# Graph attention with a softmax denominator from three terms or from two: an add of the last key tile on VectorE in place of a TensorE term

### What does this kernel compute?

```python
h = jnp.maximum(_layernorm(x), 0.0)
q, k, v = heads(h @ Wq + bq), heads(h @ Wk + bk), heads(h @ Wv + bv)
scores = jnp.einsum('bhqd,bhkd->bhqk', q, k) / math.sqrt(32)
scores = jnp.where(adj[:, None] == 0, -jnp.inf, scores)
attn = jax.nn.softmax(scores, axis=-1)        # its denominator: the sum over 1024 keys
o = jnp.einsum('bhqk,bhkd->bhqd', attn, v)
return x + merge(o) @ Wo + bo
```

### Which lines change?

The ring's key tile 7 is no term of its own any more. Two adds on VectorE, one for each pair of heads, put it onto GpSimd's sum B: one stands behind the mask of step 2 and one behind the mask of step 3 of the next sweep. Each waits for GpSimd's last add of its pair and for the exponential of its tile. The block of step 19 is p6, p7, dB in place of p6, dB, p7, d7, and dB waits for both adds. A mask that overwrites tile 7 in the ring waits for the add instead of for d7.

```diff
-BLOCKS = {8: ("p0", "p1", "p2"), 14: ("p3", "p4", "p5", "dA"), 19: ("p6", "dB", "p7", "d7")}
-TERMS = "AB7"
+BLOCKS = {8: ("p0", "p1", "p2"), 14: ("p3", "p4", "p5", "dA"), 19: ("p6", "p7", "dB")}
+TERMS = "AB"
 
 SUMMED = {1: 0, 2: 2, 3: 4, 5: 6, 6: 8}
 SUMS = 10
 SUMMED_AT = {"A": 6, "B": 10}
+
+ADD_LAST_TILE_AT = 18 - SWEEP
@@ denominators (TensorE)
                     pe.wait_ge(s["sum_done"], sums_before(V) + SUMMED_AT[term])
+                    if term == "B":
+                        pe.wait_ge(s["tile_added"], PAIRS * (V + 1))
@@ masked (VectorE)
                     if str(k) in terms_of(W):
                         dve.wait_ge(s["den_done"], terms_before(W) + terms_of(W).index(str(k)) + 1)
+                    elif k == QT - 1:
+                        dve.wait_ge(s["tile_added"], PAIRS * W + pair + 1)
                     else:
@@ new, VectorE
+            def add_last_tile(V, pair):
+
+                dve.wait_ge(s["sum_done"], sums_before(V) + SUMMED_AT["B"] - 1 + pair)
+                dve.wait_ge(s["prob_ready"], V * SWEEP + (QT - 1) * PAIRS + pair + 1)
+                nc.vector.tensor_tensor(acc[:, 1, pair, :], acc[:, 1, pair, :], ring[:, slot_of(V, QT - 1, pair), :], ALU.add)\
+                    .then_inc(s["tile_added"], 1)
@@ graph (VectorE)
                         masked(U, j, first and up == 0 and j < SWEEP)
+                        V = U * SWEEPS + j // SWEEP - 1
+                        if 0 <= V < LAST_SWEEP - 1 and ADD_LAST_TILE_AT <= j % SWEEP < ADD_LAST_TILE_AT + PAIRS:
+                            add_last_tile(V, j % SWEEP - ADD_LAST_TILE_AT)
```

More of the change, by code:

```diff
@@ L507, in fast_attention @@
                  "chunk_ready high_ready low_ready v_ready norms_ready squared score_ready score_masked prob_ready "
-                 "pv_done sum_done den_done ln_done rden_ready o_scaled o_hi_ready o_ready mask_ready x_stats x_mean ln_var rstd_ready shift_ready "
+                 "pv_done sum_done tile_added den_done ln_done rden_ready o_scaled o_hi_ready o_ready mask_ready x_stats x_mean ln_var rstd_ready shift_ready "
                  "x_normed x_biased y_ready part_added limits_ready limits_everywhere verdict_step")
```

### What does the profiler show before the change?

How to read it: one execution, slowest core, us unless ns; L and a number is a source line. 1 busy time by engine, 2 the same in 40 slices (tenths; PEclk the granted TensorE clock), 3 DMA queues, 4 the chain that set the end, 5 groups by cost and what they waited for, 6 DMA issues and landing times.

```text
span 1903.0 us, 35625 instructions
## 1 busy us (share of the span) xinstructions
PE 1839.6 (97%) x13856; PEld 780.3 (41%) x13856; DVE 1519.6 (80%) x1588; ACT 1495.4 (79%) x1772; POOL 1583.2 (83%) x701
## 2 busy tenths in 40 slices
PE   6889999999999999999999999999999999999987
PEld 4334434434444434444444444444444444344422
DVE  6788877888878887788878888788877788777775
ACT  5878896788967888679886888768887788977763
POOL 0988988888987989878898788988889889888864
PEclk9999999999999999999999999999999999999999
DMA  7423343423524335233442335424244334432211
GB/s 245 138 66 99 114 121 103 129 83 111 145 79 133 89 105 152 77 113 100 124 143 79 99 90 145 122 84 122 86 127 132 97 95 114 123 114 84 70 37 46
DMA packets 167772, 206.16 MB, mean 108 GB/s; under 512 B 18864, under 2 KB 117296, under 8 KB 167600
## 3 DMA queue, kind: packets, MB, share of 16 engines
q1 hardware_dynamic: 166736, 203.50, 37.0%
q10 hardware_dynamic: 864, 0.34, 0.1%
HBM read 153.43 MB, written 50.33 MB: 107 GB/s over the span
## 4 chain that ended last, share of the span: by engine, by line
PE 82%; DVE 9%; issue 5%; POOL 2%; ACT 1%; DMA 1%; SPq 0%; DVEq 0%; POOLq 0%; ACTq 0%
PE ps L777 22%; PE ps L764 21%; PE ps L732 15%; PE ps L814 8%; PE ps L746 8%; DVE ring L1087 7%; PE ps L739 7%; POOL acc L1311 2%; PE ps L787 1%; PE ps L728 1%; DVE stats L1122 1%; ACT ring L925 0%; DMA ring<-x 0%; PE ps L742 0%; ACT k_part L937 0%
## 5 line engine op out<-in xcount | busy, mean ns | idle before, releaser
L1087 DVE SCALAR_TENSOR_TENSOR ring<-mask,ps 128x1024 f32<-128x1024 uint8 x1024 | 1207.5, 1215 | 303.9 <-PE ps L764 285.9
L925 ACT ACTIVATE ring<-ring 128x1024 f32<-128x1024 f32 x1024 | 1071.0, 1053 | 322.6 <-DVE ring L1087 301.5
L1311 POOL TENSOR_TENSOR acc<-acc,ring 128x1024 f32<-128x1024 f32 x380 | 907.9, 2418 | 3.3 <-ACT ring L925 3.2
L1311 POOL TENSOR_TENSOR acc<-ring 128x1024 f32<-128x1024 f32 x252 | 602.2, 2410 | 275.0 <-ACT ring L925 274.8
L764 PE MATMUL ps<-q_stack,k_stack 128*128 128x512 f16 x2048 | 604.7, 382 | 35.9 <-DVE ring L1087 30.2
L777 PE MATMUL ps<-ring,v_sb 128*32 128x512 f32 x4096 | 492.6, 598 | 1.1 <-DVE o_raw L1141 1.1
L764 PEld LDWEIGHTS ps<-q_stack,k_stack 128*128 128x128 f16 x2048 | 161.3, 98 | 363.9 <-DVE ring L1087 145.9
L777 PEld LDWEIGHTS ps<-ring,v_sb 128*32 128x32 f32 x4096 | 113.6, 109 | 276.2 <-issue 245.3
L814 PE MATMUL ps<-acc,ones 128*32 128x512 f32 x1008 | 131.2, 592 | 0.0
L739 PE MATMUL ps<-wv_lo,hT_hi 128*128 128x128 f16 x1008 | 98.8, 219 | 0.0
L739 PE MATMUL ps<-wv_hi,hT_hi 128*128 128x128 f16 x1008 | 98.8, 219 | 0.0
(11 more groups left out here) (94 smaller groups left out, 1543.9 us busy)
## 6 DMA issues: line engine op xcount, KB each, us to landing
x_in<-x SPq DMA_DIRECT2D x172, 256.0 KB, 2.9
edges<-adjT SPq DMA_DIRECT2D x128, 256.0 KB, 3.9
q_stack<-q_parts SPq DMA_DIRECT2D x256, 128.0 KB, 3.2
k_stack<-k_parts SPq DMA_DIRECT2D x256, 128.0 KB, 3.4
q_parts<-q_part SPq DMA_DIRECT2D x128, 128.0 KB, 1.9
k_parts<-k_part SPq DMA_DIRECT2D x128, 128.0 KB, 1.9
out<-x_in SPq DMA_DIRECT2D x60, 256.0 KB, 2.0
ring<-x SPq DMA_DIRECT2D x4, 512.0 KB, 5.4
```

Source lines behind the costliest of these rows:

```text
L925: nc.scalar.activation(tile, tile, ACT.Exp, scale=SCALE / UP / UP).then_inc(s["prob_ready"], 1)
L1087: nc.vector.scalar_tensor_tensor(out=ring[:, slot_of(V, kt, pair), :].rearrange("p (a n) -> p a n", n=HALF), in0=mask[:, kt:kt + 1, half * ...
L1311: nc.gpsimd.tensor_tensor(acc[:, group, pair, :], first_of, ring[:, slot_of(V, kt, pair), :], ALU.add).then_inc(s["sum_done"], 1)
```

### How fast was the old version?

| what | before |
|---|---|
| time, median of 3 runs | 1906.38 us (1905.75 to 1909.68) |
| the profiled execution's span | 1903.0 us |
| TensorE matmul (PE) busy | 1839.6 us, 97% |
| VectorE (DVE) busy | 1519.6 us, 80% |
| ScalarE (ACT) busy | 1495.4 us, 79% |
| GpSimd (POOL) busy | 1583.2 us, 83% |
| granted TensorE clock | 0.9 or more of full speed in all 40 slices |
| chain that ended last | PE 82%, DVE 9%, issue 5%, POOL 2%, ACT 1%, DMA 1% |
| the same chain by line, top | L777 22%, L764 21%, L732 15%, L814 8%, L746 8%, DVE L1087 7%, L739 7% |

### What did the forecast say?

TensorE was taken to bound the kernel (82% of the chain), with the mask close in step 3. A net 0.13 us won in each of 62 sweeps, 8 us, gave 1898 us, 8 times in 10 between 1876 and 1921 us.

### Faster or slower?

Slower: a run takes 7.1% more time than it did.

| | before | after |
|---|---|---|
| time, median of 4 runs each, same chip | 1908.03 us | 2041.88 us |
| ratio, 95% interval | | 1.0714 [1.069, 1.0738] |
| the profiled execution's span | 1903.0 us | 2037.8 us |
| TensorE busy / VectorE busy | 1839.6 / 1519.6 us | 1844.8 / 1743.2 us |
| mean granted TensorE clock | 0.997 | 0.975 |

What follows compares the result with a forecast made beforehand.

Steps and rivals of the forecast that it cites:

- what the removed term is worth: Block d7 leaves TensorE's chain in 62 sweeps: 0.86 us each, at most 53 us can go.
- the serial path behind mask 2: Where the score product waits for mask 2: add, mask 3, add, dB in series, 4.5 us against 4.17.
- the length of an add: Each of 124 VectorE adds of 128x1024 was estimated at 1.2 to 1.3 us; no profile row had one.
- Its rival: Adds beside GpSimd take 1.5 us or more, most sweeps stall, about 1920 us; slower by over 0.2%: 0.33.
- VectorE's idle time would take the adds: In sweeps where mask 2 was early, adds fall into VectorE's idle time; most of 0.86 us is won.
- two of four sweeps: Of four sweeps followed, two win 0.5 to 0.86 us, one is about even and one loses.
- a net of 0.13 us won for each sweep: Gain taken for each of 62 sweeps after losses and give-back: 62 x 0.13 = 8 us.
- this give-back: Part of the gain is taken back where VectorE, with 2.4 us more each sweep, is next on the chain.
- the stall at dB: In a sweep where the score product waits for mask 2, TensorE stalls at dB, losing some 0.3 to 0.4 us.

### Why was the prediction wrong?

**The main cause.** The change exchanges a TensorE block of 0.86 us in each sweep for two adds on VectorE that stand ahead of masks 3 and 4 in a fixed order, and what these adds delay costs far more than the block. Without the third term and without adds the kernel takes 1852.8 us; with the adds in VectorE's order, 1.84 us each and read by nobody, it takes 1987.8 us. Since nobody reads the adds, these 135 us are lost through what stands behind them in VectorE's order, the masks: TensorE's idle time for masks rose from 29.5 to 133.2 us, while the masks' own wait for GpSimd fell from 20.4 to 10.1 us. About half of the 135 us comes with the adds' length beside GpSimd, as 1917.3 us were left when GpSimd's next sum was held back until the adds were done. TensorE's wait for the adds at the denominator product dB, with the low clock behind it, adds 54 us, to 2041.9 us. So the way from the kernel before to the changed one is 56 us won by the block that went, 135 us lost by the adds on VectorE and 54 us by TensorE's wait. The three are steps of one path and have this size in this order: with the third term kept, the same adds cost 78 us and not 135.

**Right in total: what the removed term is worth.** It was taken from the chain as 62 x 0.86 = 53 us at most; with it left out and nothing put in its place the kernel took 1852.8 instead of 1908.6 us, 56 us less. That the total fits is in part luck, since sweeps in the middle of the kernel gained between 0.1 and 1.7 us.

**Right in form: the serial path behind mask 2.** The forecast was that add, mask 3, add and dB would run one after another in a sweep where the score product waits for mask 2. They do. With GpSimd's next sum held back until both adds were done, so that each took 1.22 us in such a sweep, the block ended 4.5 us behind the start of the score product (from 961.36 to about 965.9 us), as forecast for 1.25 us adds. In the changed kernel it was 7.1 us.

**Wrong: the length of an add.** The sum used 1.25 us for both. In a sweep followed through the trace, where mask 2 came late, the first add took 1.22 us and the second 2.85; the mean of the 124 was 1.829 us. GpSimd starts its next sum when the exponential of step 2 is done, 0.59 us ahead of that second add, and the times fit two engines that take turns when both read SBUF. The kernel before had a hint of this: L1145, a VectorE step of the same size with two SBUF inputs, had a mean of 1.494 us. The prediction read this mean as the time beside GpSimd, but it mixes steps of 1.278 us at the least with one of 3.265 us. Its rival went by that mean, to about 1920 us, and didn't ask which GpSimd instruction would be under way when the second add began. Holding GpSimd's next sum back took the time from 2041.9 to 1956.2 us; where nobody read the adds, from 1987.8 to 1917.3.

**Wrong: that VectorE's idle time would take the adds.** This step fails even for short adds: with GpSimd's next sum held back and a mean of 1.36 us for an add, near the 1.25 us of the sum, the kernel still took 1956.2 us, 48 us more than before and outside the stated range. The prediction let two of four sweeps win because VectorE had time there before or behind its masks, and took a net of 0.13 us won for each sweep. Even with GpSimd's sum held back and the adds read by nobody, they cost 64.5 us (1852.8 to 1917.3), 1.04 us for each sweep, which alone is more than the removed term had been worth. VectorE stood idle for 238 us ahead of its masks in the kernel without adds, and the adds took only 166 us, but that idle time isn't free for them: an add delays the masks behind it, and those gate the score products two steps on and the exponentials. In the run with long adds that nobody read, the score product waited 1.69 us for mask 4, which stood behind the add. With these adds in place the kernel takes 1986.9 us with the third term and 1987.8 us without it: TensorE waits for VectorE, and a block taken off TensorE brings nothing. The prediction named this give-back and put no size of its own on it; its four sweeps come to some 0.25 us won on average, so about 0.12 us of give-back stood in the 0.13.

**Missing: the clock.** The sum priced the stall at dB as idle time only. In the sweep followed above TensorE idled 2.67 us there, and was then granted 0.57 of full speed over 4 us (1.2 GHz most of the time); dB took 1.94 us where the block had 0.86. With matmuls by zero put into the wait, the mean granted clock was 0.994 instead of 0.975 and the kernel 29.5 us faster, 2012.4 us, net of what these matmuls cost where they outlasted the wait.

**What stays open.** With GpSimd's sum held back some adds still met other GpSimd work (means of 1.34 and 1.36 us, not 1.22), so adds that are quite undisturbed would cost somewhat less than the 64.5 and 103.4 us that these two kernels, without and with TensorE's wait at dB, lost against the one without adds. In the second of them the hold also shifted GpSimd's adds onto another two-input VectorE step (75.8 us in all; 56.4 without adds, 55.2 with the hold and adds that nobody read), so how much of the 39 us between the two is TensorE's wait at dB isn't shown. No run had the adds at other places in the sweep, so how much of their cost hangs on standing ahead of masks 3 and 4, and how much on VectorE's load as a whole, isn't shown either.

### What carries over to other kernels?

An operation moved to an engine with 20% idle time costs what it delays behind itself in that engine's order: look at which product or exponential the next instruction of that engine releases, before counting idle time as free. For a VectorE instruction with two SBUF inputs, find what GpSimd does at that very moment and price it at the end of GpSimd's instruction plus its own length. Where the moved work ends a wait of TensorE, add what TensorE loses at its lower clock behind the wait.

### What did the runs show of the hardware that was not expected?

A VectorE add of 128x1024 f32 with both inputs in SBUF took 1.22 us alone and up to 2.9 us when a GpSimd add of the same size was under way, and it made GpSimd's pair of adds longer as well, 5.66 instead of 4.70 us. Masks on VectorE, whose scores come from PSUM, kept their 1.21 us beside the same GpSimd adds. And one TensorE idle time of 2.67 us was followed by a granted clock of 0.57 over 4 us, in a kernel whose TensorE was busy 91% of the span, while behind another of 1.42 us it stayed at 1.00.
